# Attention kernel on eight cores: the softmax and norm chain one step earlier in even groups, the normed rows on ScalarE

**Trace summary.** How to read it: one execution, slowest core, us unless ns; L and a number is a source line. 1 busy time by engine, 2 the same in 40 slices (tenths; PEclk the granted TensorE clock), 3 DMA queues, 4 the chain that set the end, 5 groups by cost and what they waited for, 6 DMA issues and landing times. The chain is left out here.

```text
span 1112.9 us, 20529 instructions; the slowest of 8 cores (1105.8 to 1112.9 us)
## 1 busy us (share of the span) xinstructions
PE 950.4 (85%) x6780; PEld 805.4 (72%) x6780; DVE 823.3 (74%) x1625; ACT 758.1 (68%) x2074; POOL 664.7 (60%) x811
## 2 busy tenths in 40 slices
PE   4478898889898988888988899898889888878698
PEld 4367788768887878777878888787878777744443
DVE  3455977888788779876797678877888787767554
ACT  3258787869786978477864778698778766543343
POOL 1241585958586868574957558686876776681000
PEclk9579999999999989789897889999999899889799
DMA  3034032304220431022300432043103320000000
GB/s 84 19 89 98 11 83 71 71 6 97 58 55 3 100 89 43 1 49 63 86 16 1 98 88 52 2 100 78 34 22 92 73 72 1 11 19 1 6 6 9
DMA packets 39480, 54.37 MB, mean 49 GB/s; under 512 B 11280, under 2 KB 29136, under 8 KB 39248
## 3 DMA queue, kind: packets, MB, share of 16 engines
q1 hardware_dynamic: 39216, 52.78, 20.4%
q10 hardware_dynamic: 160, 0.30, 0.1%
HBM read 5.85 MB, written 1.05 MB: 6 GB/s over the span
## 5 line engine op out<-in xcount | busy, mean ns | idle before, releaser
L1193 PE MATMUL bank<-kv_part,pick 128*128 128x256 f32 x1536 | 268.3, 313 | 17.1 <-DVE k_selected L1368 15.8
L1193 PEld LDWEIGHTS bank<-kv_part,pick 128*128 128x128 f32 x1536 | 219.8, 202 | 33.8 <-issue 23.7
L1172 PE MATMUL bank<-v_block_mean,prob_t 128*128 128x34 f32 x1536 | 200.8, 277 | 30.7 <-ACT prob_t L966 26.5
L1172 PEld LDWEIGHTS bank<-v_block_mean,prob_t 128*128 128x128 f32 x1536 | 195.7, 198 | 40.1 <-issue 38.6
L875 ACT ACTIVATE v_sel<-bank 128x256 f32<-128x256 f32 x256 | 110.7, 432 | 73.3 <-PE bank L1193 71.8
L443 POOL TENSOR_TENSOR v_prod<-v_sel,exps 128x512 f32<-128x512 f32 x128 | 134.6, 1051 | 38.5 <-DVE w_scores L1338 24.7
L1449 DVE TENSOR_REDUCE o_tok<-v_prod 128x128 f32<-128x512 f32 (+2 forms) x120 | 112.6, 947 | 59.0 <-POOL v_prod L458 45.3
L951 ACT ACTIVATE below_max<-bank,c_scores 128x256 f32<-128x256 f32 x256 | 113.0, 519 | 59.4 <-DVE c_scores L1349 59.4
L809 POOL TENSOR_TENSOR v_prod<-tok_queries,tok_keys 128x256 f32<-128x256 f32 (+1 forms) x64 | 108.1, 1702 | 73.8 <-DVE exps L1408 66.1
L1349 DVE TENSOR_REDUCE c_scores<-bank 128x2 f32<-128x512 f32 (+1 forms) x192 | 131.7, 686 | 16.9 <-PE bank L1134 11.8
L1368 DVE TENSOR_TENSOR k_selected<-bank,tok_queries 128x256 f32<-128x256 f32 x256 | 103.2, 417 | 47.8 <-ACT v_sel L875 47.6
(11 more groups left out here) (268 smaller groups left out, 2001.5 us busy)
## 6 DMA issues: line engine op xcount, KB each, us to landing
q_stack<-q_parts SPq DMA_DIRECT2D x256, 128.0 KB, 2.3
k_stack<-k_part SPq DMA_DIRECT2D x256, 32.0 KB, 1.9
prev_keys<-tok_keys SPq DMA_DIRECT2D x32, 63.5 KB
prev_values<-tok_values_gates SPq DMA_DIRECT2D x32, 63.5 KB
w_in<-attn_w SPq DMA_DIRECT2D x4, 396.0 KB, 3.3
q_parts<-moe_w SPq DMA_DIRECT2D x1, 1024.0 KB, 5.2
conv_w_raw<-conv_w SPq DMA_DIRECT2D x2, 288.0 KB, 5.5
tokens_dram<-tokens SPq DMA_DIRECT2D x2, 256.0 KB, 2.0
```

The lines of the kernel that those rows point to most:

```text
L1172: last = mm(PV[:, i * VW:(i + 1) * VW], prob_t[k % 2][:, tile_cols(f * len(tiles) + i)], vc[g][:, f, head, :], start=f == 0, stop=f == nk - 1)
L1193: last = mm(GA[n % 2][:, t * 2 * GD:(t + 1) * 2 * GD], pick[k % 2][:, tile_cols(f * len(tiles) + j - tiles[0])], cols, start=f == 0 and a ...
```

**Starting point.**

| what | before |
|---|---|
| time, median of 3 | 1113.16 us |
| the profiled execution's own time | 1114.64 us |
| its span, slowest core (all cores 1105.8 to 1112.9) | 1112.9 us |
| mean granted TensorE clock, slowest core | 0.920 |
| busy: PE / PE weight load | 950.4 us (85%) / 805.4 us (72%) |
| busy: VectorE / ScalarE / GpSimd | 823.3 us (74%) / 758.1 us (68%) / 664.7 us (60%) |
| from 97 to 940 us, about the attention phase: PE / VectorE / ScalarE / GpSimd busy | 748.4 / 670.2 / 636.7 / 585.8 us of 843 |

**Computes.**

```python
def forward(x, ...):
    for l in range(DEPTH):                      # 2
        for j in range(2):
            i = l * 2 + j
            h = layernorm(x, ln_a_g[i], ln_a_b[i])
            x = x + nsa(h, Wq[i], Wk[i], Wv[i], Wg[i], Wo[i])
        h = layernorm(x, ln_f_g[l], ln_f_b[l])
        h = h @ W1[l] + b1[l]
        h = jnp.where(h > 0, h, 0.01 * h)
        x = x + h @ W2[l] + b2[l]
    return x

def nsa(x, Wq, Wk, Wv, Wg, Wo):                 # 8 heads of 32
    ...                                          # q, k, v; kc, vc: means of blocks of 4
    sc = jnp.einsum('bhsd,bhnd->bhsn', q, kc) * scale
    pc = msoftmax(sc, cmask[None, None])
    oc = jnp.einsum('bhsn,bhnd->bhsd', pc, vc)   # compressed attention
    ...                                          # top block by pc, own block: gathered
    sf = jnp.einsum('bhsd,bhskd->bhsk', q, sk) * scale
    pf = msoftmax(sf, fmask)
    of = jnp.einsum('bhsk,bhskd->bhsd', pf, sv)  # selected attention
    ...                                          # window of 2 tokens: ow
    g = jax.nn.sigmoid(x @ Wg).reshape(b, s, 3, H).transpose(0, 3, 1, 2)
    o = g[..., 0:1] * oc + g[..., 1:2] * of + g[..., 2:3] * ow
    return o.transpose(0, 2, 1, 3).reshape(b, s, H * DH) @ Wo
```

**Change tried.** In the odd groups the pieces o0 and o1 go one step up, into the last step of the group before, and y goes to step 0. In the periods that project for an even group without an FFN before it, h, k, q and t all go one step up. In the even groups the softmax chain on VectorE and ScalarE, and the sums behind it, go one step up as well. The scaling of the normed rows (one VectorE operation over 128x512) becomes eight ScalarE operations of 128x64, placed at the start of step 3 or 7. GpSimd's norm work moves from local product 2 to ahead of product 0. The low part of the layer weights moves from VectorE to GpSimd. Pieces now take the two spare banks in the order of their steps.

```diff
--- before.py
+++ after.py
@@ -568,12 +568,13 @@
 
         SOURCES = {"r": ROUTED[0:2], "y": ["o0", "o1"], "U0": ["F0"], "U1": ["F1"], "Y": ["U0", "U1"], "k": NORMED}
         START, TAIL = -1, GIS
-        STEPS = {"o0": 0, "o1": 0, "y": 1, "F0": 3, "F1": 3, "U0": 4, "U1": 4, "Y": 5, "n0": 10, "n1": 10, "r": 11}
+        STEPS = {"o0": 0, "o1": 0, "y": 1, "n0": 10, "n1": 10, "r": 11}
+        STEPS_BEFORE_H = {"o0": -1, "o1": -1, "y": 0, "F0": 3, "F1": 3, "U0": 4, "U1": 4, "Y": 5}
         STEPS_SAME_H = {"k": 2, "q0": 3, "q1": 4, "t0": 5, "t1": 6, "t2": 6, "t3": 7, "t4": 7, "t5": 8, "t6": 9, "t7": 10}
-        STEPS_NEXT_H = {"h0": 5, "h1": 5, "k": 6, "q0": 7, "q1": 7, "t0": 8, "t1": 8, "t2": 9, "t3": 9, "t4": 10, "t5": 10, "t6": 11, "t7": 11}
+        STEPS_NEXT_H = {"h0": 4, "h1": 4, "k": 5, "q0": 6, "q1": 6, "t0": 7, "t1": 7, "t2": 8, "t3": 8, "t4": 9, "t5": 9, "t6": 10, "t7": 10}
         STEPS_AFTER_FFN = {"h0": 7, "h1": 7, "k": 8, "q0": 8, "q1": 9, "t0": 9, "t1": 10, "t2": 10, "t3": 11, "t4": 11, "t5": 12, "t6": 12, "t7": 12}
 
-        CENTRED_AT, FFN_CENTRED_AT = STEPS["y"] + 1, STEPS["Y"] + 1
+        CENTRED_AT, NORMED_H_AT, FFN_NORMED_H_AT = STEPS_BEFORE_H["y"] + 1, 3, 7
 
         def norms_until(it):
 
@@ -587,15 +588,17 @@
 
 
 
-            def __init__(self, name, gi, step, bank, n, reads):
-                self.name, self.gi, self.g, self.step, self.bank, self.n, self.reads = name, gi, gi % GROUPS, step, bank, n, reads
+            def __init__(self, name, gi, step, reads):
+                self.name, self.gi, self.g, self.step, self.reads = name, gi, gi % GROUPS, step, reads
                 self.kind, self.which = name[0], name[1:]
 
         def plan_pieces():
 
-            plan, count = {}, 0
+            plan = {}
             for period in range(START, TAIL + 1):
                 out, nxt, steps, named = period - 2, period + 1, dict(STEPS), []
+                if out % GROUPS == GROUPS - 1:
+                    steps.update(STEPS_BEFORE_H)
                 if 0 <= out < GIS:
                     named += [(n, out) for n in OUTPUT + (FFN if has_ffn(out) else [])]
                 if nxt < GIS:
@@ -606,9 +609,11 @@
                 made, plan[period] = {}, []
                 for name, gi in named:
                     reads = [made[n] for n in SOURCES.get(name, []) if n in made]
-                    made[name] = Piece(name, gi, steps[name], count % 2, count // 2, reads)
+                    made[name] = Piece(name, gi, steps[name], reads)
                     plan[period].append(made[name])
-                    count += 1
+            in_order = sorted(((period * UNITS + p.step, p) for period in plan for p in plan[period]), key=lambda x: x[0])
+            for count, (_, p) in enumerate(in_order):
+                p.bank, p.n = count % 2, count // 2
             return plan
 
         PLAN = plan_pieces()
@@ -616,7 +621,7 @@
         def at_step(gi, k):
 
             at = gi * UNITS + k
-            return [p for period in (gi - 1, gi) if period != START for p in PLAN.get(period, []) if period * UNITS + p.step == at]
+            return [p for period in (gi - 1, gi, gi + 1) if START < period < TAIL for p in PLAN.get(period, []) if period * UNITS + p.step == at]
 
         def ln_shift(p):
 
@@ -655,7 +660,9 @@
             return head, UNIT_TILES[u], 1 if u == 0 else 2
 
 
-        SUMS = {6: [0], 7: [1], 8: [2], 9: [3], 10: [4, 5], 11: [6, 7]}
+        LOCAL_SUMS = [{2: [0], 3: [1], 4: [2], 5: [3, 4]}, {2: [0], 3: [1], 4: [2], 5: [3], 6: [4]}]
+        SUMS = [{6: [0], 7: [1], 8: [2], 9: [3, 4], 10: [5, 6, 7]}, {6: [0], 7: [1], 8: [2], 9: [3], 10: [4, 5], 11: [6, 7]}]
+        SOFTMAX_AT = [2, 3]
 
         def weigh_tile(eng, gi, g, j):
 
@@ -789,7 +796,7 @@
 
                     keys, queries = (t[:].rearrange("p (f r) n -> p f r n", f=HALVES) for t in (tok_k, tok_q[g]))
                     for i in range(BLK + 1):
-                        if i == CENTRED_AT and gi % GROUPS == GROUPS - 1:
+                        if i == 0 and gi % GROUPS == GROUPS - 1:
                             out = gi - GROUPS
                             if has_ffn(out):
                                 ffn_deviation(layer_of(out) // FFN_EVERY, image_of(out))
@@ -821,8 +828,8 @@
                     pool.wait_ge(m["cmp_copied"], gi * UNITS + UNITS + 1)
                     pool.wait_ge(m["local_ready"], (gi + 2) * (BLK + 1))
                     for j in range(TILES):
-                        if j <= 1 and has_ffn(gi - 1) and gi + 2 < GIS:
-                            attention_deviation((gi - 1) // GROUPS + BATCH, [j])
+                        if j == 1 and has_ffn(gi - 1) and gi + 2 < GIS:
+                            attention_deviation((gi - 1) // GROUPS + BATCH)
                         if j == PAIR_TILES and gi == GIS - 2:
                             deviation(None)
                         if j >= 2:
@@ -847,6 +854,11 @@
                     moe = st.moe
                     pool.wait_ge(m["moe_split"], 1)
                     g_.tensor_tensor(moe.w1[1], w1_in, moe.w1[0].bitcast(F32), ALU.subtract).then_inc(m["moe_split2"], 1)
+
+                def low_weights(l):
+
+                    pool.wait_ge(m["w_split"], l + 1)
+                    g_.tensor_tensor(w_tok[1][:], w_in, w_tok[0][:].bitcast(F32), ALU.subtract).then_inc(m["w_split2"], 1)
 
                 pool.sem_inc(m["gained"], 1)
                 pool.sem_inc(m["rstd_ready"], 1)
@@ -862,6 +874,8 @@
                         pool.wait_ge(m["o_ready"], (gi - 1) * TILES)
                     mean_values(gi, g)
                     local_scores(gi, g)
+                    if gi % PER_LAYER == PER_LAYER - 1 and gi + 1 < GIS:
+                        low_weights(layer_of(gi) + 1)
                     if gi:
                         weighted_values(gi - 1, 1 - g)
                 low_expert_weights()
@@ -928,6 +942,23 @@
                             act.wait_ge(free, p.n + 2)
                             act.sem_inc(m["tok_copied"], TILES)
 
+                def normed_rows(n, ready):
+
+                    act.wait_ge(m["rstd_ready"], n)
+                    act.wait_ge(m["gained"], n)
+                    for j in range(TILES):
+                        last = nc.scalar.activation(h[:, j, :], ln.xg[:, j, :], ACT.Identity, scale=ln.rstd[:, j:j + 1])
+                    last.then_inc(m[ready], 1)
+
+                def norm_ends(gi, k):
+
+                    out = gi - GROUPS
+                    it = out // GROUPS + BATCH
+                    if k == NORMED_H_AT and has_ffn(out):
+                        normed_rows(norms_until(it) - (it < ITS), "f_normed")
+                    if k == (FFN_NORMED_H_AT if has_ffn(out) else NORMED_H_AT) and it < ITS:
+                        normed_rows(norms_until(it), "h_ready")
+
                 def keep_selected(gi, g, k, part):
 
                     head, unit_tiles, _ = unit(k)
@@ -985,6 +1016,8 @@
                     for p in at_step(gi, k - 1):
                         piece(p)
                     one, two, three = (behind(gi, k, lag) for lag in (1, 2, 3))
+                    if gi % GROUPS == GROUPS - 1:
+                        norm_ends(gi, k)
                     if three:
                         keep_selected(*three, 0)
                     if two:
@@ -992,13 +1025,13 @@
                         pick_first(*two)
                     if three:
                         keep_selected(*three, 1)
+                    if k == SOFTMAX_AT[gi % GROUPS] + 1 and gi:
+                        softmax_exps(gi - 1, (gi - 1) % GROUPS)
                     if k < UNITS:
                         below_max(gi, gi % GROUPS, k)
                     if one:
                         probabilities(*one)
                         hot_keys(*one)
-                    if k == 4 and gi:
-                        softmax_exps(gi - 1, (gi - 1) % GROUPS)
 
                 def expert_rows():
 
@@ -1238,27 +1271,11 @@
                     dve.wait_ge(m["f_split"], s + 1)
                     tt(f_w1[1][:], f_in, f_w1[0][:].bitcast(F32), ALU.subtract).then_inc(m["f_split2"], 1)
 
-                def scaled(it):
-
-                    dve.wait_ge(m["gained"], it)
-                    return normalised_with_gain(nc, h[:], ln)
-
                 def centre(x, parts=(0, 1, 2)):
 
                     last = layer_norm(nc, chain, x, ln, parts, m["centred"])
                     if 2 in parts:
                         last.then_inc(m["var_ready"], 1)
-
-                def norm_end(it):
-
-                    dve.wait_ge(m["rstd_ready"], norms_until(it))
-                    scaled(norms_until(it)).then_inc(m["h_ready"], 1)
-
-                def ffn_norm_end(s, b):
-
-                    it = (s * FFN_EVERY + FFN_EVERY - 1) * BATCH + b
-                    dve.wait_ge(m["rstd_ready"], norms_until(it + BATCH) - (it + BATCH < ITS))
-                    scaled(norms_until(it + BATCH) - (it + BATCH < ITS)).then_inc(m["f_normed"], 1)
 
```

(30 more changed lines are left out.)

**After the run.** Run time went up by 2.8%.

The changed kernel takes 1143.86 us against 1112.97 us before, a ratio of 1.0275 (95% interval 1.0207 to 1.0343). It is 31 us slower where 8 us less were forecast. Its four times also lie further apart, 1136.8 to 1151.3 us against 1112.1 to 1115.3.

The account below looks back on a forecast made before the run. TensorE was taken as the attention phase's busiest engine, its remaining idle time many short waits on other engines. The sum was 1113.2 - 11 (norm waits) - 2 (VectorE) + 5 (ScalarE) = 1105 us, range 1095 to 1115.

Parts of the forecast that it names:

- GpSimd's weighting is not what TensorE waits for: Even groups, softmax one step up: GpSimd is fed sooner, counted as nothing, but o0 and o1 go up without new wait.
- most of TensorE's 14.3 us for the normed rows goes: Attention phase, norm: TensorE's 5 waits for VectorE's scaled rows, 14.3 us, mostly vanish with the earlier norm, some 11 us.
- eight small operations on ScalarE cost about 5 us in new waits: Start of a step, ahead of picks and probabilities: a fifth of ScalarE's added 23.5 us becomes new waits, 5 us.
- the bound of 294 ns: Norm rows on ScalarE: each of the eight small operations takes no more than the copy of 128x68, 294 ns.
- the 23.5 reckoned: Norm rows on ScalarE: eight operations are up to 2.4 us a norm, 23.5 us over ten norms.
- VectorE's lighter load brings 2 us: VectorE loses ten operations, 16.4 us busy, and the low weights; its sums and products come sooner, counted at 2 us.
- The forecast of the other side: o0 and o1 precede GpSimd's last tiles, or ScalarE holds picks and probabilities back: about 1120 us; chance of slower 0.16.

**Why the prediction was wrong.**

**The main cause.** The loss comes from the order of steps in the even groups. The change puts VectorE's last three sums of weighted values into step 10 and asks for their result, for the output pieces, at the end of step 11. In the group that was followed, GpSimd starts that work only 3.0 us sooner than before and needs 25.5 us for it without a pause, so VectorE stands in step 10 for the last tiles, and TensorE stands about 3.1 us in one piece at the end of each of seven even groups, 22 us a core. During each of these waits, or at most 0.8 us behind it, the granted clock falls to 1.2 GHz, in 56 of 56 places on eight cores (0 of 56 before); the time at 1.2 GHz in the attention phase went from 114.0 to 159.5 us. With the output pieces in step 0 and the sums as changed the kernel took 1163.4 us; with nothing but the sums put back into their old steps on top of that, the last two in step 11, 1123.9 us. With GpSimd's work 4.8 us shorter and the sums spread as two, two and two over steps 8 to 10, everything else as changed, it took 1113.0 us, as before the change; the shorter work alone left it at 1150.7 us and the spread sums alone at 1127.6 us. Neither remedy is enough alone: with the shorter work the last result stayed as late, since GpSimd waits for VectorE's sums before it has a free buffer; with the spread sums it came in time, but VectorE waits for GpSimd a step sooner and holds up other work of TensorE's (24.7 us of waits for the selected keys on one core, 12.4 in the changed kernel). The two engines take turns over two buffers.

**The claim that GpSimd's weighting is not what TensorE waits for, so that the output pieces can go up without a new wait.** This is the step that failed. The view of waits showed almost nothing (1.4 us in 3 places), but a wait of nothing is not slack. In group 4 of core 7 in the kernel before, the last sum ended 55.1 us into the group and TensorE asked for it at 55.3: 0.2 us were in hand, and over all cores and even groups never more than 0.5. The change moved the demand up by 7.3 us and the supply by 4.1. The sum of a prediction needs that difference, which two rows of the timeline give.

**The claim that most of TensorE's 14.3 us for the normed rows goes, some 11 us.** In kind right: on the slowest cores 6.3 us were left, so 8.0 us went. Those were three waits ahead of the FFN. The two that stayed, 6.3 us before and after, are for the norm behind the FFN, and the change leaves the steps of the FFN's last piece and of those transposes where they were. The waits for prob_t fell by 12.2 us beside it. But the groups that ran faster only came sooner to the sums. That gain was turned into the new wait: TensorE reached step 11 at 44.9 us where it had been at 48.5.

**The claim that eight small operations on ScalarE cost about 5 us in new waits.** Each was recorded with 354 ns, over the bound of 294 ns that was taken from a copy; that bound was itself a mean over two shapes (264 ns for the copy of 128x68 alone, 355 for 128x136). But the eight follow one another every 0.24 us and overlap: they kept ScalarE busy for 20.2 us over ten norms, less than the 23.5 reckoned. In the old order of steps the moves between engines cost nothing that can be measured: 1116.8 us, ratio 1.0010 (0.9994 to 1.0027). ScalarE's slack took them whole.

**The claim that VectorE's lighter load brings 2 us.** It was not seen, and the load hardly became lighter. The rows and the low weights took 21.8 us of VectorE's time on the mean core, yet its busy time only fell from 820.8 to 818.8 us. A step sooner, its small softmax operations run beside GpSimd's products. The first product for the denominators, 128x32, met an idle GpSimd in 108 of 128 cases before and took 215 ns there; after the change 120 of 128 overlap an operation of GpSimd and take 806 ns on average. VectorE also waited longer: for v_sel from 40.5 to 87.8 us on the slowest cores.

**The clock was no term of the sum.** Of the 25.6 us that the mean core lost in the attention phase, 10.4 are waits and 15.2 are the same matmuls at the lower clock: 45.5 us more at 1.2 GHz, about a third of a microsecond for each. The Trainium skill, "TensorE: Matmul & The Clock Gate", section "HAM oscillation — how this bites in real kernels", tells of a kernel whose matmuls wait for a DMA between bursts, and whose clock is throttled anew at every such wait. Here the waits are for VectorE and not for a DMA; otherwise this trace agrees, with a fall at each of the seven waits of 3.1 us on every core. The metric takes the slowest core, and in the profiled executions the cores spread by 22.9 us where they had spread by 7.1, so it moved more (31 us) than the mean core (26.1).

**Why one engine's wait stopped four.** VectorE's next unit maximum stood behind the last sum (it began at 331.20 us, where the sum before it ran to 331.28), though its scores had been in PSUM for some 6 us. The Trainium skill, "PSUM — Partial Sum Buffer", section "Engine vs sequencer instructions", says that the queues of ScalarE, VectorE and GpSimd are strictly first in, first out. The trace agrees: the maximum, ready since about 325.4 us, started only when the three sums ahead of it had.

**The forecast of the other side** named output pieces that come before GpSimd has weighted its last tiles, and priced it at 1120 us, with 16% for slower. The mechanism was there, and so were its waits: it reckoned 20 us of new ones against 13 us won, and 22 us of waits for the sums came. What it lacked was the clock behind them, 15.2 us on the mean core, and the wider spread of the cores.

What stays open: whether the earlier norm can win anything once the sums are in time. The best arrangement tried is level with the kernel before, and the old order of steps with the same shorter work of GpSimd's took 1112.5 us. GpSimd's earlier place for its norm work was not tried alone: there it waits 73.2 us for VectorE's part of the norm where it waited 29.4, and still 49.7 us in the kernel that came back to 1113.0 us. What the 3.1 us wait would cost without the fall of the clock was not tried either.

**What to carry to other kernels.**

Before work is moved up a step, take from the timeline when each side of its waits is ready and when it is asked for: a wait of zero can be a slack of 0.2 us. When a producer and a consumer take turns over two buffers, shortening one does nothing unless the other's places in its queue move as well, and a sum that waits in an in-order queue holds back all that stands behind it. Price a new stall of TensorE with the matmuls behind it: here 10.4 us more of waits came with 15.2 us of slower matmuls.

**What the runs showed of the hardware that was not expected.**

- The sum of TensorE's waits does not tell the time at the lower clock. Before, 104.8 us of waits in the attention phase went with 114.0 us at 1.2 GHz, 89 of them in the first and last group and the four around the FFNs; with only the sums spread earlier on the changed kernel 107.4 us of waits went with 147.3 us.
- Nor does the length of one wait decide alone. At the end of the even groups the clock fell in 17 of 56 places where TensorE waited 1.5 us for the sums, in 42 of 56 where it mostly waited 1.9 us for the selected keys, and in all 56 where it waited 3.1 us for the sums. But where it mostly waited 3.0 us for prob_t, with the output pieces in step 0, it fell in only 42 of 56.
- ScalarE operations that follow one another overlap in the records: eight of 128x64 with a scale per row, 354 ns each, start 0.24 us apart.
- A VectorE operation of 128x32 with two inputs from SBUF took 215 ns where GpSimd was idle (108 cases, kernel before) and 806 ns where it overlapped an operation of GpSimd (120 cases, kernel after).
